# Row numbers one step earlier, and the last expert's end tile by tile, in a mixture-of-experts kernel

## The chip, the core and the metric

The kernel runs on one core of a Trainium2 chip. The metric is the device time of one execution in microseconds (us). The core's engines run side by side and each takes its own instructions in order: PE (TensorE, matrix products), DVE (VectorE), ACT (ScalarE), POOL (GpSimd) and SP, which here only issues transfers. They wait for each other on semaphores that the kernel counts up by hand.

## What is computed

A state-space mixer is followed by a mixture of experts, each inside a layer norm and a residual sum. The part that matters here is the second (8192 tokens of width D = 512, 16 experts, F = 2048, each expert takes the 512 tokens with the highest router probability):

```
probs = softmax(xn @ router.T + bias)
_, idx = top_k(logits.T, 512)              # per expert
xe = xn[idx]                               # gather 512 rows
h = gelu(xe @ fc1.T + b1);  y = h @ fc2.T + b2
output[idx] += y * gates;  gate_sums[idx] += gates
output = where(gate_sums > 0, output / gate_sums, output)
x = x + layernorm(output)
```

## The kernel before

Each float32 product is made of three matmuls: every operand is split into a rounded head and the rest, its tail (two tiles each: `xet`, `w1`, `w2`, `hr`). The experts follow one another on all engines, e = 0 to 15, and each has 16 steps f, one for 128 of the 2048 hidden units. In step f:

- PE does `up(f)` (first layer, 12 matmuls of 128x512) and then `down(f-1)` (second layer, 12 matmuls into the four PSUM banks that hold the output of the expert's CT = 4 tiles of 128 tokens). After the last `up`, `down(14)` and `down(15)` follow.
- ACT does `hidden(f)`: gelu out of PSUM (L1507), then the head of the result (L1509); then the heads of the weights of step f+2 (L1500, L1501).
- DVE does `hidden_tail(f)` (L1602), for which `down(f)` waits (semaphore `h_tail`), then the tails of the weights of step f+2 (L1595, L1597) and the two transposes of the weights of step f+3 (L1585, L1589).

The rest is written by hand into numbered steps, between these. For the next expert: PE builds the list of its tokens (L1455, step 1), DVE reads it (steps 1 and 3) and makes the row numbers in `index` (L1613, L1616) at step INDEXED = 5. POOL's `fetch` then gathers the token rows with 16 indirect transfers (L1855, part 0) and the gates with four more (L1839, part 1). At steps 11 to 14, from GATHERED = 11, DVE turns the gathered tokens (L1623), ACT rounds them (`token_heads`, L1514) and DVE makes their tails (`token_tails`, L1636). In each of these steps the turn stands ahead of `hidden_tail(f)`.

For the expert before, e-1, which is finished late (from expert 1 on): its output rows are added to what earlier experts left there (DVE, steps 0 to 2) and written back by POOL (L1863, `write_rows`), and their moments are taken (DVE, steps 2 to 4, the last of it L1712). POOL's `scale_late` (L1868 to L1874, seven small operations, semaphore `l_scaled`) turns the moments into a factor and an offset. ACT's `norm_late` (L1519) applies them at steps 6 and 7, two tiles each. POOL reads the next rows (L1899, `read_rows`, which waits for the norms), adds the result to the residual (L1906, `add_late`) and writes it out (L1913, `write_out`). Rows that no later expert touches are finished in units of 256 rows, of which an expert takes two or three (`scale_unit`, `add_unit`, L1892). An expert that comes after one with three units has one more `add_unit` ahead of `scale_late`; this holds for experts 5, 8, 12 and 15.

The last expert's end runs through whole: `weigh` of four tiles (L1677), moments of four (L1706, L1712), POOL's seven operations, four norms on ACT (L1519), four additions on DVE (L1824), four writes by POOL (L1913).

## Time and profile before

| | us |
|---|---|
| median of 3 runs | 2504.32 (2499.67 to 2505.85) |
| profiled execution, its time | 2495.41 |
| its span, first to last instruction | 2493.6 |
| busy PE, DVE, POOL, ACT | 2265.3, 1845.3, 1389.9, 1080.9 |
| mean granted clock of TensorE, share of full speed | 0.958 |

The experts take the time from about 1000 us to the end. A wait of an engine is printed in square brackets, with what ended it; the chain of work that ended last alternates in this stretch between PE's matmuls, POOL's gathers and DVE.

### The profile page before, as it was taken

Reading aid. Unit: us, or ns where it says so; the run is one execution under the profiler, and the core shown is the slowest. Engines: PE = TensorE matmul, PEld = TensorE weight load, DVE = VectorE, ACT = ScalarE, POOL = GpSimd, SP = SyncE. Lnnn points to the kernel's source line nnn. Section 1 sums busy time; section 2 is a strip of 40 time slices with the busy share of each in tenths; the row PEclk is TensorE's granted clock in tenths of the full one; section 3 lists DMA queues with packets and bytes.
Section 4 is the critical chain, followed back from the end, with each engine's and each line's share of the span. In section 5 each row is a group of like instructions: output and inputs, shape, how many; then the busy total and the mean of one; then the engine's idle time right before and its main releaser. Section 6 shows DMA issues by size and latency. Waiting matters only on the chain.

```text
span 2493.6 us, 32640 instructions
## 1 busy us (share of the span) xinstructions
PE 2265.3 (91%) x10471; PEld 1794.2 (72%) x10471; DVE 1845.3 (74%) x3308; ACT 1080.9 (43%) x1789; POOL 1389.9 (56%) x1597
## 2 busy tenths in 40 slices
PE   7998999999999701999999999999999999999996
PEld 3477777777777501788887777877878887887875
DVE  6664565565656488668798798898898898898784
ACT  4653323332232200445455455555455455555552
POOL 5621546454454521327568568568667668667653
PEclk9998999999999855999999999999999999999998
DMA  8985344344431150579988979989988998998981
GB/s 284 312 283 204 122 145 139 126 140 141 155 129 69 69 78 26 95 129 171 193 183 176 212 177 183 202 181 190 208 184 171 199 197 183 200 200 172 222 178 62
DMA packets 400213, 417.01 MB, mean 167 GB/s; under 512 B 37520, under 2 KB 304800, under 8 KB 393920
## 3 DMA queue, kind: packets, MB, share of 16 engines
q1 hardware_dynamic: 367568, 332.61, 57.0%
q0 software_dynamic: 29504, 81.23, 12.1%
q10 hardware_dynamic: 2992, 1.32, 0.2%
q8 instruction: 76, 1.25, 0.2%
q14 instruction: 73, 0.60, 0.1%
HBM read 296.99 MB, written 118.08 MB: 166 GB/s over the span
## 4 chain that ended last, share of the span: by engine, by line
PE 22%; DVE 16%; POOL 9%; issue 9%; DMA 4%; ACT 1%; POOLq 0%; ACTq 0%; DVEq 0%; PEldq 0%
PE bank L1427 21%; POOL e_xe L1855 8%; DMA e_xe<-xn,e_idx_part 3%; DVE e_hr L1602 2%; DVE e_w L1597 2%; DVE e_xet L1636 2%; DVE e_w1t L1585 2%; DVE e_w2t L1589 2%; DVE e_w L1595 2%; DVE e_xt L1623 1%; DVE e_share L1686 0%; ACT e_h L1507 0%; DVE e_idx L1616 0%; ACT e_hr L1509 0%; PE bank L1455 0%
## 5 line engine op out<-in xcount | busy, mean ns | idle before, releaser
L1427 PE MATMUL bank<-e_w,e_hr 128*128 128x512 f32 x3072 | 752.9, 395 | 35.8 <-DVE e_hr L1602 34.9
L1427 PE MATMUL bank<-e_xet,e_w 128*128 128x512 f32 x3072 | 737.7, 390 | 3.7 <-DVE e_xet L1636 3.7
L1427 PEld LDWEIGHTS bank<-e_w,e_hr 128*128 128x128 f32 x3072 | 576.5, 189 | 170.3 <-DVE e_hr L1602 50.9
L1427 PEld LDWEIGHTS bank<-e_xet,e_w 128*128 128x128 f32 x3072 | 578.6, 188 | 124.7 <-issue 4.1
L1855 POOL DMA_INDIRECT e_xe<-xn,e_idx_part x240 | 314.5, 1310 | 175.0 <-issue 96.1
L1507 ACT ACTIVATE e_h<-bank,b 128x512 f32<-128x512 f32 x256 | 176.0, 687 | 520.0 <-PE bank L1427 519.3
L821 PE MATMUL bank<-m_xt,w_in 128*128 128x512 f32 x1536 | 374.0, 399 | 6.1 <-DVE m_xt L1004 6.1
L821 PEld LDWEIGHTS bank<-m_xt,w_in 128*128 128x128 f32 x1536 | 288.2, 189 | 74.3 <-DVE m_xt L1004 6.3
L1602 DVE TENSOR_TENSOR e_hr<-e_h,e_hr 128x512 fp32r<-128x512 f32 x256 | 196.9, 769 | 147.8 <-ACT e_hr L1509 147.8
L1500 ACT CAST e_w<-e_w1t 128x512 fp32r<-128x512 f32 x256 | 158.3, 618 | 168.2 <-DVE e_w2t L1589 168.2
L1597 DVE TENSOR_TENSOR e_w<-e_w2t,e_w 128x512 fp32r<-128x512 f32 x256 | 200.9, 785 | 0.0
L821 PE MATMUL bank<-w_out,m_yr 128*128 128x512 f32 x768 | 189.6, 403 | 2.3 <-DVE m_yr L1060 2.2
L1595 DVE TENSOR_TENSOR e_w<-e_w1t,e_w 128x512 fp32r<-128x512 f32 x256 | 184.9, 722 | 0.3
L1585 DVE STREAM_TRANSPOSE e_w1t<-e_w1n 128x512 uint32<-128x512 uint32 x256 | 179.4, 701 | 0.0
L821 PEld LDWEIGHTS bank<-w_out,m_yr 128*128 128x128 f32 x768 | 143.3, 190 | 43.8 <-DVE m_yr L1060 10.4
L1589 DVE STREAM_TRANSPOSE e_w2t<-e_w2n 128x512 uint32<-128x512 uint32 x256 | 170.4, 665 | 0.0
L1509 ACT CAST e_hr<-e_h 128x512 fp32r<-128x512 f32 x256 | 158.9, 621 | 8.1
L1501 ACT CAST e_w<-e_w2t 128x512 fp32r<-128x512 f32 x256 | 157.7, 616 | 0.0
L910 ACT ACTIVATE m_v<-m_v,m_small 128x512 f32<-128x512 f32 x64 | 47.0, 805 | 239.8 <-POOL m_small L960 239.8
L957 POOL TENSOR_SCALAR m_small<-m_mv 128x4 f32<-128x4 f32 x16 | 3.2, 198 | 264.6 <-DVE m_mv L1082 264.6
L1863 POOL DMA_INDIRECT acc<-e_share,e_idx x56 | 56.7, 1012 | 149.2 <-DVE e_share L1686 136.4
L1018 DVE BATCH_NORM_STATS2 m_six<-m_v 128x6 f32<-128x512 f32 x64 | 44.4, 694 | 96.9 <-POOL m_v L963 96.9
(263 smaller groups left out, 3003.6 us busy)
## 6 DMA issues: line engine op xcount, KB each, us to landing
e_w1n<-in_L_ffn_fc_weight_dram SPq DMA_DIRECT2D x256, 256.0 KB, 8.2
e_w2n<-in_L_ffn_fc_weight_dram SPq DMA_DIRECT2D x256, 256.0 KB, 8.7
raw<-decay SPq DMA_DIRECT2D x16, 1088.0 KB, 5.7
acc<-m_zero SPq DMA_DIRECT2D x16, 1056.0 KB, 5.3
e_u_ac<-acc SPq DMA_DIRECT2D x32, 528.0 KB, 8.3
xg<-in_L_attn_x_dram SPq DMA_DIRECT2D x16, 1024.0 KB, 7.4
x_turned<-at_in SPq DMA_DIRECT2D x16, 1024.0 KB, 5.0
at_in<-x_turned SPq DMA_DIRECT2D x16, 1024.0 KB, 5.3
```

The source lines that it names most:

```text
L821: ins = pe.matmul(bank, w, m, start=first_mm and n == 0, stop=last_mm and n == len(ops) - 1)
L1427: ins = pe.matmul(bank, w, m, start=first_mm and n == 0, stop=last_mm and n == len(ops) - 1)
L1500: act.copy(w1[0][:, f % 4], w1t[:, f % 2]).then_inc(w1_head, 1)
L1501: act.copy(w2[0][:, f % 4], w2t[:, f % 2]).then_inc(w2_head, 1)
L1507: act.activation(h[:, f % 2], c.bank[4 + f % 2][:], ACT.Gelu, bias=c.b1[:, e, f:f + 1]).then_inc(h_ready, 1)
L1509: act.copy(hr[0][:, f % 2], h[:, f % 2]).then_inc(h_head, 1)
L1585: dve.transpose(blocks_turned(w1t[:, f % 2]).bitcast(U32), w1n[:, q % 2].rearrange("p (i k) d -> p k i d", k=Q)[:, k].rearrange("p i (c a) ...
L1589: dve.transpose(w2t[:, f % 2].rearrange("p (n b) -> p n b", b=BLK).bitcast(U32), w2n[:, q % 2, :, k * BLK:(k + 1) * BLK].bitcast(U32)).the ...
L1595: dve.tensor_tensor(w1[1][:, f % 4], w1t[:, f % 2], f32(w1[0][:, f % 4]), ALU.subtract).then_inc(w1_tail, 1)
L1597: dve.tensor_tensor(w2[1][:, f % 4], w2t[:, f % 2], f32(w2[0][:, f % 4]), ALU.subtract).then_inc(w2_tail, 1)
L1602: dve.tensor_tensor(hr[1][:, f % 2], h[:, f % 2], f32(hr[0][:, f % 2]), ALU.subtract).then_inc(h_tail, 1)
L1855: pool.indirect_dma_start(out=xe[:, n], out_offset=None, in_=xn_parts, in_offset=at, bounds_check=DT * N - 1).then_inc(xe_in, 16)
```

## The change

The change has two parts. In the first, `index` moves from step 5 to step 4, `fetch` part 0 is issued by POOL ahead of `scale_late` rather than behind it, and `norm_late` moves from steps 6 and 7 to steps 9 and 10. In the second, the last expert's end is done tile by tile: PE does `down(14)` and `down(15)` for one tile, then for the next; DVE takes each tile's moments, adds a variance term made in step 14, and makes the offset; POOL does only the power (the inverse square root), one tile at a time; ACT and DVE apply and add per tile.

```diff
-        LIST_AT, INDEXED, GATHERED = 1, 5, 11
+        LIST_AT, INDEXED, GATHERED = 1, 4, 11
...
+            def last_two(e):
+                for t in range(CT):
+                    for f in (FT - 2, FT - 1):
+                        if t == 0:
+                            pe.wait_ge(h_tail, FT * e + f + 1)
+                            pe.wait_ge(w2_tail, FT * e + f + 1)
+                        ins = three(c.bank[t][:], [([m[:, f % 2, t * P:(t + 1) * P] for m in hr], [w[:, f % 4] for w in w2])],
+                                    False, f == FT - 1)
+                    ins.then_inc(y_done, 1)
...
-                            if f == 6:
+                            if f == 9:
                                 norm_late(e - 1, (0, 1))
-                            if f == 7:
+                            if f == 10:
                                 norm_late(e - 1, (2, 3))
...
-            norm_late(E - 1, range(CT))
+            for t in range(CT):
+                act.wait_ge(l_factors, t + 1)
+                act.activation(yb[:, t], share[:, t, 0:D], ACT.Identity, bias=l_small[:, 4, t:t + 1],
+                               scale=l_small[:, 3, t:t + 1]).then_inc(l_normed, 1)
...
+            def moments_of_last(e, t):
+                dve.wait_ge(y_read, CT * e + t + 1)
+                last_step(dve.bn_stats(l_six[:, t], share[:, t, 0:D]))
+                last_step(dve.bn_aggr(l_mv[:, t], l_six[:, t]))
+                dve.tensor_tensor(l_small[:, 2, t:t + 1], l_mv[:, t, 1:2], l_small[:, 1, t:t + 1], ALU.add).then_inc(l_variance, 1)
...
+                    if final(e):
+                        weigh(e, j, 0)
+                        for t in range(CT):
+                            if t < CT - 1:
+                                weigh(e, j, t + 1)
+                            moments_of_last(e, t)
+                            if t > 0:
+                                offset_of_last(t - 1)
+                            if t > 1:
+                                add_last(e, t - 2)
+                        offset_of_last(CT - 1)
+                        add_last(e, CT - 2)
+                        add_last(e, CT - 1)
...
                 add_unit(e - 1, 2)
+                if not final(e):
+                    fetch(e + 1, 1 - j, 0)
                 if late(e - 1):
                     scale_late(e - 1)
                 if not final(e):
-                    fetch(e + 1, 1 - j, 0)
                     fetch(e + 1, 1 - j, 1)
...
-            scale_late(E - 1)
+            for t in range(CT):
+                pool.wait_ge(l_variance, t + 1)
+                pool.tensor_tensor(l_small[:, 3, t:t + 1], l_small[:, 2, t:t + 1], c.minus_half[:, 0:1], ALU.pow
+                                   ).then_inc(l_scaled, 1)
             write_out(E - 1)
```

POOL, in one of the middle experts, before: the rows written back, the seven operations of `scale_late`, the 16 gathers and the gates.

```order
L1863 DMA acc<-e_share,e_idx 8192x528 x4
L1868 TENSOR_SCALAR e_l_small<-e_share 128x4
L1869 TENSOR_TENSOR e_l_small<-e_l_small 128x4
L1870 TENSOR_SCALAR e_l_small<-e_l_small 128x4
L1871 TENSOR_TENSOR e_l_small<-e_l_small,e_l_mv 128x4
L1872 TENSOR_TENSOR e_l_small<-e_l_small,minus_half 128x4
L1873 TENSOR_TENSOR e_l_small<-e_l_mv,e_l_small 128x4
L1874 TENSOR_SCALAR e_l_small<-e_l_small 128x4
L1855 DMA e_xe<-xn,e_idx_part 128x128 x16
L1839 DMA e_gp<-probs,e_idx 128x16 x4
```

The same place after the change (the line numbers are those of the changed file, and L1915 to L1921 are `scale_late`).

```order
L1910 DMA acc<-e_share,e_idx 8192x528 x4
L1902 DMA e_xe<-xn,e_idx_part 128x128 x16
L1915 TENSOR_SCALAR e_l_small<-e_share 128x4
L1916 TENSOR_TENSOR e_l_small<-e_l_small 128x4
L1917 TENSOR_SCALAR e_l_small<-e_l_small 128x4
L1918 TENSOR_TENSOR e_l_small<-e_l_small,e_l_mv 128x4
L1919 TENSOR_TENSOR e_l_small<-e_l_small,minus_half 128x4
L1920 TENSOR_TENSOR e_l_small<-e_l_mv,e_l_small 128x4
L1921 TENSOR_SCALAR e_l_small<-e_l_small 128x4
L1886 DMA e_gp<-probs,e_idx 128x16 x4
```

The 16 gathers now stand ahead of `scale_late`, and the gates behind it.

ACT, around step 11 of a middle expert, before: the weight heads of step 10, `hidden(11)`, the weight heads of step 11 and the first `token_heads` (out `e_xet`).

```order
L1500 CAST e_w<-e_w1t 128x512 [waits e_h_done,e_w_turned]
L1501 CAST e_w<-e_w2t 128x512
L1507 ACTIVATE e_h<-bank,b 128x512 [waits e_h_tail,e_h_done]
L1509 CAST e_hr<-e_h 128x512 [waits e_h_ready]
L1500 CAST e_w<-e_w1t 128x512 [waits e_h_done,e_w_turned]
L1501 CAST e_w<-e_w2t 128x512
L1514 ACTIVATE e_xet<-e_xt,nw 128x512 [waits e_xe_turned]
```

The same place after the change.

```order
L1533 ACTIVATE e_yb<-e_share,e_l_small 128x512 [waits e_l_scaled]
L1533 ACTIVATE e_yb<-e_share,e_l_small 128x512
L1521 ACTIVATE e_h<-bank,b 128x512 [waits e_h_tail,e_h_done]
L1523 CAST e_hr<-e_h 128x512 [waits e_h_ready]
L1514 CAST e_w<-e_w1t 128x512 [waits e_h_done,e_w_turned]
L1515 CAST e_w<-e_w2t 128x512
L1528 ACTIVATE e_xet<-e_xt,nw 128x512 [waits e_xe_turned]
```

The second half of `norm_late` (out `e_yb`), which waits for `l_scaled`, now stands between the weight heads of step 10 and `hidden(11)`; the first half stands in the same way between those of step 9 and `hidden(10)`.

DVE at the end of the last expert, before: the last `hidden_tail`, and four operations for each of four tiles.

```order
L1602 TENSOR_TENSOR e_hr<-e_h,e_hr 128x512
L1677 SCALAR_TENSOR_TENSOR e_share<-bank,e_gate,e_share 128x512 x4
L1706 BN_STATS e_l_six<-e_share 128x6 x4
L1712 BN_AGGR e_l_mv<-e_l_six 128x2 x4
L1824 TENSOR_TENSOR e_x1r<-e_x1r,e_yb 128x512 x4
```

The same place after the change, from the last `hidden_tail` to the offset of the first tile.

```order
L1619 TENSOR_TENSOR e_hr<-e_h,e_hr 128x512
L1696 SCALAR_TENSOR_TENSOR e_share<-bank,e_gate,e_share 128x512 x2
L1728 BN_STATS e_l_six<-e_share 128x6
L1729 BN_AGGR e_l_mv<-e_l_six 128x2
L1730 TENSOR_TENSOR e_l_small<-e_l_mv,e_l_small 128x1
L1696 SCALAR_TENSOR_TENSOR e_share<-bank,e_gate,e_share 128x512
L1728 BN_STATS e_l_six<-e_share 128x6
L1729 BN_AGGR e_l_mv<-e_l_six 128x2
L1730 TENSOR_TENSOR e_l_small<-e_l_mv,e_l_small 128x1
L1734 SCALAR_TENSOR_TENSOR e_l_small<-e_l_mv,e_l_small 128x1
```

The moments of a tile now follow the `weigh` of the next, and each tile's variance, offset and addition stand apart.

## Rows read from the trace of the kernel before

A row of a timeline holds the start (us), the duration (us), the engine, the line, the operation, what it writes and reads, and, in brackets, how long the engine was idle before it and what ended that. Where several instructions of one kind follow each other they stand in one row (xN).

**Rows 1.** The page, costliest groups: the matmuls of the second layer and their idle time.

```profile
L1427 PE MATMUL bank<-e_w,e_hr 128*128 128x512 f32 x3072 | 752.9, 395 | 35.8 <-DVE e_hr L1602 34.9
```

**Rows 2.** Who waits for the gathers of line 1855: us in total, times.

```profile
  DVE e_xt L1623: 69.7, 15
```

**Rows 3.** PE timeline: the list matmuls of experts 1, 2 and 14 (start, us).

```profile
1098.09 1.07 PE L1455 MATMUL bank<-e_hot_tok,e_hot_hi 128*128 128x128 bf16 x16
...
1186.59 1.07 PE L1455 MATMUL bank<-e_hot_tok,e_hot_hi 128*128 128x128 bf16 x16
...
2297.58 1.07 PE L1455 MATMUL bank<-e_hot_tok,e_hot_hi 128*128 128x128 bf16 x16
```

**Rows 4.** PE timeline of expert 11: down(10), down(11) and down(13).

```profile
2074.80 2.88 PE L1427 MATMUL bank<-e_w,e_hr 128*128 128x512 f32 x12
...
2083.06 4.54 PE L1427 MATMUL bank<-e_w,e_hr 128*128 128x512 f32 x12 [2.65 <-DVE e_hr L1602]
...
2096.93 3.04 PE L1427 MATMUL bank<-e_w,e_hr 128*128 128x512 f32 x12 [1.07 <-DVE e_hr L1602]
```

**Rows 5.** DVE timeline of expert 11.

```profile
2042.22 0.32 DVE L1712 BATCH_NORM_AGGREGATE e_l_mv<-e_l_six 128x2 f32<-128x6 f32 x4
...
2046.77 0.66 DVE L1613 TENSOR_SCALAR e_idx_part<-e_tokens 32x16 uint32<-32x16 f32 x4
...
2070.93 0.69 DVE L1602 TENSOR_TENSOR e_hr<-e_h,e_hr 128x512 fp32r<-128x512 f32 x1 [0.42 <-ACT e_hr L1509]
...
2081.72 0.71 DVE L1623 STREAM_TRANSPOSE e_xt<-e_xe 128x512 uint32<-128x512 uint32 x1 [6.15 <-DMA e_xe<-xn,e_idx_part]
...
2089.59 6.08 DVE L1636 SCALAR_TENSOR_TENSOR e_xet<-e_xt,nw,e_xet 128x512 fp32r<-128x512 f32 x1
```

**Rows 6.** POOL timeline of expert 11.

```profile
2042.64 0.25 POOL L1868 TENSOR_SCALAR e_l_small<-e_share 128x4 f32<-128x4 f32 x1 [3.37 <-DVE e_l_mv L1712]
...
2045.78 0.20 POOL L1874 TENSOR_SCALAR e_l_small<-e_l_small 128x4 f32<-128x4 f32 x1
...
2048.98 1.17 POOL L1855 DMA_INDIRECT e_xe<-xn,e_idx_part  x1 [3.01 <-DVE e_idx L1616]
...
2074.13 1.01 POOL L1855 DMA_INDIRECT e_xe<-xn,e_idx_part  x1 [0.30 <-issue]
...
2090.07 5.04 POOL L1906 TENSOR_TENSOR e_x1r<-e_x1r,e_yb 128x512 f32<-128x512 f32 x4
```

**Rows 7.** ACT timeline of expert 11: norm_late, and hidden(10).

```profile
2050.09 1.52 ACT L1519 ACTIVATE e_yb<-e_share,e_l_small 128x512 f32<-128x512 f32 x2
...
2069.56 0.69 ACT L1507 ACTIVATE e_h<-bank,b 128x512 f32<-128x512 f32 x1 [3.05 <-PE bank L1427]
```

**Rows 8.** DVE timeline of experts 2 and 12: moments combined, and row numbers.

```profile
1208.88 0.34 DVE L1712 BATCH_NORM_AGGREGATE e_l_mv<-e_l_six 128x2 f32<-128x6 f32 x4
...
1214.33 0.66 DVE L1613 TENSOR_SCALAR e_idx_part<-e_tokens 32x16 uint32<-32x16 f32 x4
...
2138.80 0.33 DVE L1712 BATCH_NORM_AGGREGATE e_l_mv<-e_l_six 128x2 f32<-128x6 f32 x4
...
2142.06 0.66 DVE L1613 TENSOR_SCALAR e_idx_part<-e_tokens 32x16 uint32<-32x16 f32 x4
```

**Rows 9.** Timeline of the last expert's end, all engines.

```profile
2465.95 5.60 PE L1427 MATMUL bank<-e_w,e_hr 128*128 128x512 f32 x24
...
2467.59 0.69 DVE L1602 TENSOR_TENSOR e_hr<-e_h,e_hr 128x512 fp32r<-128x512 f32 x1 [3.42 <-ACT e_hr L1509]
...
2469.55 2.79 DVE L1677 SCALAR_TENSOR_TENSOR e_share<-bank,e_gate,e_share 128x512 f32<-128x512 f32 x4 [1.27 <-PE bank L1427]
...
2472.25 2.46 DVE L1706 BATCH_NORM_STATS2 e_l_six<-e_share 128x6 f32<-128x512 f32 x4
...
2476.40 1.04 POOL L1872 TENSOR_TENSOR e_l_small<-e_l_small,minus_half 128x4 f32<-128x4 f32 x1
...
2480.52 1.48 POOL L1913 DMA_INDIRECT out_dram<-e_x1r,e_idx  x1 [2.51 <-DVE e_x1r L1824]
```

More of the change, by code:

```diff
@@ L1327, in experts @@
                  "xe_in row_in0 row_in1 row_in2 row_in3 rows_ordered rows_turned gp_in xe_turned xe_head xe_tail gate_ready share_ready shared "
-                 "l_in l_added l_preset l_written l_six_done l_stats l_scaled l_normed l_x1_in l_summed l_fixed l_own "
+                 "l_in l_added l_preset l_written l_six_done l_stats l_scaled l_normed l_x1_in l_summed l_fixed l_own l_last l_variance l_factors "
                  "u_in0 u_in1 u_in2 u_six_done u_stats u_scaled u_normed u_summed u_out0 u_out1 u_out2").split()
@@ L1487, in pair @@
                                 fold_list(e + 1)
-                        if f > 0:
+                        if f > 0 and not (final(e) and f == FT - 1):
                             down(e, f - 1)
-                    down(e, FT - 1)
+                    if final(e):
+                        last_two(e)
+                    else:
+                        down(e, FT - 1)
             for i in range(PAIRS):
@@ L1665, in list_of @@
                 dve.scalar_tensor_tensor(tokens[:], lst[:, 0], float(P), lst[:, 1], ALU.mult, ALU.add).then_inc(tokens_ready, 1)
+            last_steps = [0]
             def take_gates(e, j):
@@ L1696, in preset_rows, with last_step, offset_of_last, add_last @@
                 if tiles[-1] == CT - 1:
-                    dve.tensor_tensor(share[:, :, D], share[:, :, D], gate[:, j], ALU.add)
+                    last_step(dve.tensor_tensor(share[:, :, D], share[:, :, D], gate[:, j], ALU.add))
+                    last_step(dve.tensor_scalar(l_small[:, 0], share[:, :, D], 1e-16, EPS ** 0.5, ALU.max, ALU.mult))
+                    last_step(dve.tensor_tensor(l_small[:, 1], l_small[:, 0], l_small[:, 0], ALU.mult))
                     dve.wait_ge(l_preset, CT * (e - LATE + 1))
+            def last_step(ins):
+                ins.then_inc(l_last, 1)
+                last_steps[0] += 1
+                dve.wait_ge(l_last, last_steps[0])
+            def moments_of_last(e, t):
[3 more added lines that the diff above has]
+                dve.tensor_tensor(l_small[:, 2, t:t + 1], l_mv[:, t, 1:2], l_small[:, 1, t:t + 1], ALU.add).then_inc(l_variance, 1)
+            def offset_of_last(t):
+                dve.wait_ge(l_scaled, E - 1 - LATE + t + 1)
+                dve.scalar_tensor_tensor(l_small[:, 4, t:t + 1], l_mv[:, t, 0:1], -1.0, l_small[:, 3, t:t + 1], ALU.mult, ALU.mult
+                                         ).then_inc(l_factors, 1)
+            def add_last(e, t):
+                dve.wait_ge(l_normed, CT * (e - LATE) + t + 1)
+                dve.wait_ge(l_x1_in, 16 * CT * (e - LATE + 1))
+                dve.tensor_tensor(x1r[:, t], x1r[:, t], yb[:, t], ALU.add).then_inc(l_summed, 1)
             def stats_late(e, tiles):
@@ L1809, in pair @@
                             preset_rows(e, j, (2, 3))
-                    if late(e):
+                    if final(e):
+                        weigh(e, j, 0)
[10 more added lines that the diff above has]
+                        add_last(e, CT - 1)
+                    elif late(e):
                         for t in range(CT):
@@ L1817, in _ @@
                 pair(i)
-            for t in range(CT):
-                stats_late(E - 1, (t,))
-            aggr_late(E - 1)
-            for t in range(CT):
-                dve.wait_ge(l_normed, CT * (E - 1 - LATE) + t + 1)
-                dve.wait_ge(l_x1_in, 16 * CT * (E - LATE))
-                dve.tensor_tensor(x1r[:, t], x1r[:, t], yb[:, t], ALU.add).then_inc(l_summed, 1)
         @block.gpsimd
```

2 lines of the change are left out of this document (1 added, 1 removed).

## The prediction

> **What bounds the kernel now.** I read the page first, then the waits of PE, then the timelines of one expert on each engine, and last the end of the program. In the expert stage PE is nearly always busy, and what it waits for is one thing: the tail of the hidden units that DVE makes. The second layer's matmuls stood still for 35.8 us, 34.9 of them for that [rows 1]. DVE in turn stood 69.7 us, in 15 waits, for the gathered tokens of the next expert [rows 2].
>
> How much of the time this is can be read from the list matmuls, one set per expert at a fixed place in PE's order. Expert 1, which finishes nobody late, took 88.50 us from its list to the next (1098.09 to 1186.59). Experts 2 to 13 took 1110.99 us (1186.59 to 2297.58), 92.58 each [rows 3]. So 4.08 us per expert, 49 us in all, is the most that a change of order in these twelve could give.
>
> Expert 11 shows where they go. 24 matmuls last 5.60 us [rows 9] and 12 last 2.88 [rows 4], so 12 take 2.72 and a step (an `up` and a `down`) 5.44. `down(10)` starts on time at 2074.80. `down(11)` is due at 2080.24 and starts at 2083.06, since DVE had waited 6.15 us for the gather until 2081.72 with `hidden_tail(11)` queued behind [rows 4, 5]. Those 12 matmuls then last 4.54 instead of 2.88 us: 1.66 lost to slow matmuls behind the wait. `down(13)` is due at 2091.12 and starts at 2096.93, 5.8 us late in all. The second delay has another cause: POOL's `add_late` runs from 2090.07 to 2095.11, and DVE's `token_tails(1)`, begun at 2089.59, lasts 6.08 us and ends 0.56 after POOL [rows 5, 6]. `hidden_tail(13)` follows it; PE goes on 1.26 us after DVE is free.
>
> **Part one, the row numbers.** At step 4 `index` stands where the combining of the moments stands now. In expert 11 that is 2042.22 instead of 2046.77, 4.55 us earlier [rows 5]. In expert 2 it is 5.45 (1214.33 less 1208.88), and in expert 12, which follows an expert with three units, 3.26 [rows 8]. Of the twelve, five are like expert 2, four like 11, three (5, 8, 12) like 12. The first gather follows the start of `index` by 2.21 us (2048.98 less 2046.77), so in expert 11 it starts at 2044.43. That removes DVE's wait: the tokens land at 2077.2 instead of 2081.7, before DVE asks for them (below). PE cannot get more from this than its 49 us.
>
> The price is on ACT. `scale_late` now stands behind the 16 gathers, which take 26.16 us (2048.98 to 2075.14); they end at 2070.59. The seven operations take 3.34 us (2042.64 to 2045.98) [rows 6], so the factor is there at about 2074.0. ACT reaches its new place for `norm_late` at 2066.51 (2069.56 less the 3.05 it stands idle), and waits 7.5 us. The two norms take 1.52 us [rows 7], and `hidden(10)`, queued behind them, starts at 2075.55 instead of 2069.56, 6.0 us late. `hidden_tail(10)` ends 2.06 us after that start (2069.56 to 2071.62) [rows 5, 7], so at 2077.6, and `down(10)` is due at 2074.80. **PE waits 2.8 us in a place where it waits for nothing now.** In experts like 2 this is 1.9, in those like 12 4.1. If slow matmuls follow, as behind the 2.65 us in expert 11 [rows 4], 1.66 comes on top.
>
> The add moves too. It comes 41.09 us after the first gather, now with `scale_late` (3.41 with its gap) in between: at 2088.93, ending at 2093.97. DVE is free 0.56 later and `down(13)` starts 1.26 after that, at 2095.8, 4.7 us behind 2091.12. The wait at `down(10)`, with or without slow matmuls (2.8 to 4.5), lies inside this: the add decides. Today's expert 11 loses 5.8, so it gains 1.1. By the same sum an expert like 2 loses 3.8 (its add comes 0.9 earlier), one like 12 6.0 (1.3 later). Today the losses are uneven, and an expert whose `hidden_tail(13)` comes out ahead of the add loses little. In the new order it cannot: PE is late by then, and the add comes sooner. The sum over twelve is 5 x 3.8 + 4 x 4.7 + 3 x 6.0 = 56 against 49, so +7; if the four also start like expert 2, since the additions that delay DVE early in an expert depend on how the one before ended, 52, +3. I take **+5**. From both sides: if the add hides nothing and only the new wait is left, 5 x 1.9 + 4 x 2.8 + 3 x 4.1 = 33, that is -16; if wait, slow matmuls and a second wait as today's 1.07 us are all paid in full, 5.8 in each as in today's expert 11, 70, that is +21.
>
> The Trainium skill (SBUF — State Buffer, "Who interferes with whom") says that a DVE instruction with two SBUF inputs and a reading POOL instruction exclude each other for one whole instruction, and whichever starts first has the port. The row of 6.08 us shows otherwise in one point: the DVE operation started 0.48 us before POOL's four additions and still waited for all four. By the rule it would lose one addition (1.26 us) at most.
>
> Costed at nothing: the gates, now behind `scale_late`, are read a step of the next expert later; cover gone, DVE would wait in step 10. SP's order is untouched; what it waits for from POOL (rows written) moves by the add's 1 to 2 us and nothing on PE waits for it. In expert 15, which gathers nothing, `norm_late` comes three steps (16.3 us) later, and with it POOL's reading of the old rows, the add and the reading of the residual. DVE wants the old rows in step 13 and the residual only at the very end. Without that cover the end would wait, up to some 3 us. Experts 0 and 14 I leave as they are.
>
> **Part two, the end.** `hidden_tail(15)` ends at 2468.28. Now `down(14)` (24 matmuls from 2465.95 with `down(15)`) hides it; in the new order PE has three matmuls, 0.68 us, before it waits, so it stands 1.65 us and then does 21 matmuls in 4.76: done at 2473.1 instead of 2471.55 [rows 9]. DVE then works without a gap from the second tile's end at about 2470.5: three more `weigh` at 0.70, four moments at about 0.95 (0.62 for the statistics, the rest small), two offsets at 0.13, one addition at 0.70, together 6.9. The last variance is there at 2477.4. The power takes 1.04 us for four columns; for one I take 0.6, between nothing and 1.04. POOL's first write starts behind it, at about 2478.3 instead of 2480.52 [rows 9], and the four follow as now. **-2.2**, between -3 and 0 (a wait between POOL's powers and DVE could eat it).
>
> **The sum.** +5 - 2.2 = +2.8 on the span of 2493.6. The profiled execution (2495.41 with what lies around the span) was 8.9 faster than the median of 2504.32; on the median the sum makes **2507**. The measurement tells 0.3% (7.5 us) from nothing, so this is no change.
>
> **The rivals.**
>
> *The gain comes through, faster.* The 16 gathers could be issued quicker: each takes at least 1.01 + 0.30 us [rows 6], 16 of them 21.0 instead of 26.2. Then the factor comes 5.2 us sooner, `hidden(10)` is 0.8 late, which `down(10)`, 3.2 us after the end of `hidden_tail(10)` at present (2071.62 to 2074.80), does not feel, and the add lies ahead of DVE's critical step. Of the 49 us about 40 go: 2504 - 40 - 2 = 2462. For it: some gathers do issue at 1.31. Against: the gathers of expert 11 took 26.16 with the same DVE work beside them. 0.13.
>
> *The new wait puts DVE behind, slower.* Behind `hidden_tail(10)` DVE still has a step's work with a unit's moments in it before `hidden_tail(11)`, which by my sum comes only 0.2 us before PE needs it. If it comes late, the wait, the slow matmuls and the add's hold are paid one after the other, as `down(11)` and `down(13)` do today: the 70 above, 2504 + 21 - 2 = 2523. It decides as soon as DVE's step is longer than 5.44. 0.24.
>
> *The add lets DVE in between its four additions.* Then the twelve cost the wait at `down(10)` (33 by the sum above) and slow matmuls in about half of them (10), 43 instead of 49: 2504 - 6 - 2 = 2496. The row of 6.08 us [rows 5] speaks against it, through all four additions. The rule cited above speaks for it. 0.06.
>
> *The row numbers don't come earlier*, because the list is not read in time: `norm_late` would wait 4.5 us more and each expert lose as much, 2550 and above. Between the reading of the list (step 3) and `index` a whole step remains. 0.02.
>
> **Numbers.** My case has 0.55, with a range of its own from 2497 to 2515 (1 us per expert either way). The range 2488 to 2524 leaves out the gain, the lost row numbers and some of my case's edge, under 0.2. Faster (below 2496.8): the gain, half of the third rival and 0.07 of mine, 0.23. Slower (above 2511.8): the second and fourth, and 0.10 of mine, with a little for what I have not seen, 0.33. Same: 0.44.
>
> **What would show it.** Right: DVE's waits for the gather gone; ACT idle 6 to 8 us for POOL ahead of the first norm; PE waiting 2 to 4 us at `down(10)` in experts 2 to 13, and again around the add; the twelve at about 93 us each; the first of the last four writes some 2 us earlier against `hidden_tail(15)`. Wrong: `hidden(10)` on time, or the factor ready by 2067 in expert 11's terms.

## The result and the profile after

The changed kernel took 2476.6 us (median of 5 runs, 2473.9 to 2478.9), the kernel before, beside it on the same chip, 2499.7 (2492.6 to 2505.9). The ratio is 0.9905, with a 95% interval of 0.9885 to 0.9925. The change made the kernel faster by about 1%. The prediction had said no change (2507, range 2488 to 2524), so it was wrong, and the time lies 11 us below its range; 4.6 us of that are the kernel before, which was that much faster here than the 2504.3 from which the prediction started.

The profiled spans are 2493.6 before and 2475.4 after, 18.2 us apart. On the page, PE's wait in the second layer fell from 35.8 us to 27.2 [rows 1]:

```profile
L1427 PE MATMUL bank<-e_w,e_hr 128*128 128x512 f32 x3072 | 746.6, 393 | 27.2 <-DVE e_hr L1619 26.2
```

Who waits for the gathers, which were 69.7 us in 15 waits [rows 2]:

```profile
  DVE e_xt L1640: 3.6, 2
```

DVE's wait for the tokens is nearly gone. ACT now waits for the factor instead; this is from the list of waits (us in total, times, longest):

```profile
ACT e_yb L1533 <- POOL e_l_small L1921: 74.5, 13, 7.3
...
PE bank L1427 <- DVE e_hr L1619: 26.2, 22, 2.4
```

The list matmuls of experts 1, 2 and 14 [rows 3]:

```profile
1097.16 1.07 PE L1466 MATMUL bank<-e_hot_tok,e_hot_hi 128*128 128x128 bf16 x16
...
1185.57 1.07 PE L1466 MATMUL bank<-e_hot_tok,e_hot_hi 128*128 128x128 bf16 x16
...
2282.61 1.07 PE L1466 MATMUL bank<-e_hot_tok,e_hot_hi 128*128 128x128 bf16 x16
```

Experts 2 to 13 took 1097.04 us instead of 1110.99, so 13.95 of the 18.2 us lie there. Another 1.02 lie ahead of expert 2 (1186.59 less 1185.57), 1.65 between the list of expert 14 and the last `hidden_tail`, and 1.58 behind that.

Expert 11, PE: `down(10)`, `down(11)` and `down(13)` [rows 4].

```profile
2066.63 3.02 PE L1427 MATMUL bank<-e_w,e_hr 128*128 128x512 f32 x12 [1.05 <-DVE e_hr L1619]
...
2072.20 2.88 PE L1427 MATMUL bank<-e_w,e_hr 128*128 128x512 f32 x12
...
2084.30 3.04 PE L1427 MATMUL bank<-e_w,e_hr 128*128 128x512 f32 x12 [1.06 <-DVE e_hr L1619]
```

PE waits at `down(10)`, where it waited for nothing, and no longer at `down(11)`. ACT of the same expert, `hidden(4)`, the norm and `hidden(10)` [rows 7]:

```profile
2027.54 0.69 ACT L1521 ACTIVATE e_h<-bank,b 128x512 f32<-128x512 f32 x1 [3.42 <-PE bank L1427]
...
2063.11 1.52 ACT L1533 ACTIVATE e_yb<-e_share,e_l_small 128x512 f32<-128x512 f32 x2 [5.98 <-POOL e_l_small L1921]
2064.53 0.67 ACT L1521 ACTIVATE e_h<-bank,b 128x512 f32<-128x512 f32 x1
```

POOL: first and last gather, first and last operation of `scale_late`, the additions [rows 6].

```profile
2034.25 1.05 POOL L1902 DMA_INDIRECT e_xe<-xn,e_idx_part  x1 [5.14 <-DVE e_idx L1633]
...
2059.20 1.01 POOL L1902 DMA_INDIRECT e_xe<-xn,e_idx_part  x1 [0.30 <-issue]
2060.28 0.26 POOL L1915 TENSOR_SCALAR e_l_small<-e_share 128x4 f32<-128x4 f32 x1
...
2062.87 0.20 POOL L1921 TENSOR_SCALAR e_l_small<-e_l_small 128x4 f32<-128x4 f32 x1
...
2077.45 5.05 POOL L1953 TENSOR_TENSOR e_x1r<-e_x1r,e_yb 128x512 f32<-128x512 f32 x4
```

DVE: the token tails that meet these additions, and `hidden_tail(13)` [rows 5].

```profile
2078.28 4.77 DVE L1653 SCALAR_TENSOR_TENSOR e_xet<-e_xt,nw,e_xet 128x512 fp32r<-128x512 f32 x1
2082.98 0.70 DVE L1640 STREAM_TRANSPOSE e_xt<-e_xe 128x512 uint32<-128x512 uint32 x1
2083.61 0.64 DVE L1619 TENSOR_TENSOR e_hr<-e_h,e_hr 128x512 fp32r<-128x512 f32 x1
```

The end of the program: PE behind the last `hidden_tail`, POOL's last residual read, its four powers and the first write [rows 9].

```profile
2450.97 0.69 DVE L1619 TENSOR_TENSOR e_hr<-e_h,e_hr 128x512 fp32r<-128x512 f32 x1 [3.01 <-ACT e_hr L1523]
...
2451.72 5.05 PE L1427 MATMUL bank<-e_w,e_hr 128*128 128x512 f32 x21 [1.57 <-DVE e_hr L1619]
```

```profile
2450.01 1.01 POOL L1966 DMA_INDIRECT e_x1r<-x,e_idx  x1 [0.31 <-issue]
2455.94 0.59 POOL L2014 TENSOR_TENSOR e_l_small<-e_l_small,minus_half 128x1 f32<-128x1 f32 x1 [4.92 <-DVE e_l_small L1730]
...
2461.03 1.00 POOL L2014 TENSOR_TENSOR e_l_small<-e_l_small,minus_half 128x1 f32<-128x1 f32 x1 [0.69 <-DVE e_l_small L1730]
2462.22 1.57 POOL L1960 DMA_INDIRECT out_dram<-e_x1r,e_idx  x1 [0.18 <-issue]
```

From the end of the last `hidden_tail` to the first write it is 10.56 us (2462.22 less 2451.66) instead of 12.24.

### The profile page after: what moved, and what is told of

The parts are those of the page before. It is cut to its first block, busy times and chain, and to the rows that moved or that the text cites. A ratio compares the mean times of both kernels' runs of the same rounds, so it can differ in the third digit from the quotient of the medians.

```text
span 2475.4 us, 32645 instructions
## 1 busy us (share of the span) xinstructions
PE 2257.7 (91%) x10471; PEld 1788.1 (72%) x10471; DVE 1843.3 (74%) x3318; ACT 1079.6 (44%) x1789; POOL 1384.2 (56%) x1594
## 4 chain that ended last, share of the span: by engine, by line
DVE 23%; PE 17%; POOL 10%; issue 9%; ACT 2%; POOLq 0%; DMA 0%; DVEq 0%; PEldq 0%
PE bank L1427 17%; POOL e_xe L1902 8%; DVE e_w L1614 4%; DVE e_w1t L1602 3%; DVE e_hr L1619 3%; DVE e_w2t L1606 3%; DVE e_w L1612 2%; DVE e_xet L1653 2%; DVE e_share L1705 1%; DVE e_l_six L1748 1%; DVE e_xt L1640 1%; DVE e_u_six L1762 1%; ACT e_h L1521 1%; ACT e_hr L1523 1%; POOL e_l_small L1919 1%
## 5 line engine op out<-in xcount | busy, mean ns | idle before, releaser
L1427 PE MATMUL bank<-e_w,e_hr 128*128 128x512 f32 x3072 | 746.6, 393 | 27.2 <-DVE e_hr L1619 26.2
L1902 POOL DMA_INDIRECT e_xe<-xn,e_idx_part x240 | 308.2, 1284 | 186.9 <-DVE e_idx L1633 95.9
L1619 DVE TENSOR_TENSOR e_hr<-e_h,e_hr 128x512 fp32r<-128x512 f32 x256 | 181.6, 709 | 210.0 <-ACT e_hr L1523 209.9
L1614 DVE TENSOR_TENSOR e_w<-e_w2t,e_w 128x512 fp32r<-128x512 f32 x256 | 226.1, 883 | 0.0
L1612 DVE TENSOR_TENSOR e_w<-e_w1t,e_w 128x512 fp32r<-128x512 f32 x256 | 174.7, 682 | 0.3
```

What stands on the lines that cost most here:

```text
L1427: ins = pe.matmul(bank, w, m, start=first_mm and n == 0, stop=last_mm and n == len(ops) - 1)
L1612: dve.tensor_tensor(w1[1][:, f % 4], w1t[:, f % 2], f32(w1[0][:, f % 4]), ALU.subtract).then_inc(w1_tail, 1)
L1614: dve.tensor_tensor(w2[1][:, f % 4], w2t[:, f % 2], f32(w2[0][:, f % 4]), ALU.subtract).then_inc(w2_tail, 1)
L1619: dve.tensor_tensor(hr[1][:, f % 2], h[:, f % 2], f32(hr[0][:, f % 2]), ALU.subtract).then_inc(h_tail, 1)
L1902: pool.indirect_dma_start(out=xe[:, n], out_offset=None, in_=xn_parts, in_offset=at, bounds_check=DT * N - 1).then_inc(xe_in, 16)
```

## The experiments

Each was timed against the kernel before on the same chip, in five rounds unless said otherwise. The ratios stand with their 95% intervals.

| run | us | ratio to before | experts 2 to 13, us |
|---|---|---|---|
| the change | 2476.6 | 0.9905 (0.9885 to 0.9925) | 1097.0 |
| 1 order part alone | 2480.9 | 0.9931 (0.9916 to 0.9947) | 1100.4 |
| 2 end part alone | 2500.1 | 0.9999 (0.9982 to 1.0015) | |
| 3 row numbers alone | 2498.9 | 0.9998 (0.9980 to 1.0016) | 1119.2 |
| 4 gathers first alone | 2556.0 | 1.0243 (1.0221 to 1.0265) | 1169.2 |
| 5 norms at 10, 11 | 2468.4 | 0.9886 (0.9864 to 0.9907) | 1092.4 |
| 6 add and write in turn | 2477.5 | 0.9916 (0.9894 to 0.9937) | 1098.8 |
| 7 both of these | 2511.5 | 1.0055 (1.0035 to 1.0076) | 1123.0 |
| 8 PE's end as before | 2475.6, one execution | | |
| 9 as 6, preset by tile | 2471.6 | 0.9903 (0.9889 to 0.9916) | 1091.6 |
| 10 as 7, preset by tile | 2473.9 | 0.9910 (0.9897 to 0.9924) | 1089.5 |
| 11 additions 2.5 us later | 2475.0 | 0.9915 (0.9902 to 0.9929) | 1092.3 |
| 12 as 5, PE's end as before | 2467.1 | 0.9885 (0.9870 to 0.9900) | 1090.3 |
| 13 additions one at a time | 2463.3 | 0.9866 (0.9845 to 0.9886) | 1087.0 |
| 14 12 and 13 together | 2461.4 | 0.9855 (0.9835 to 0.9876) | 1081.9 |
| 15 the units' additions too | 2452.7 | 0.9821 (0.9800 to 0.9842) | 1074.2 |
| 16 before, additions one at a time | 2487.6 | 0.9964 (0.9951 to 0.9976) | 1101.6 |
| 17 factor 1.1 us later | 2496.5 | 0.9997 (0.9981 to 1.0012) | 1126.2 |
| 18 as 15, PE's end as changed | 2454.8 | 0.9824 (0.9805 to 0.9842) | 1075.2 |

The last column comes from one profiled execution each; that of run 17 was 14 us slower than the run's median.

### Which part gained

Run 1 is the kernel before with part one, run 2 the changed kernel without it:

```diff
-        LIST_AT, INDEXED, GATHERED = 1, 5, 11
+        LIST_AT, INDEXED, GATHERED = 1, 4, 11
...
+                if not final(e):
+                    fetch(e + 1, 1 - j, 0)
                 if late(e - 1):
                     scale_late(e - 1)
                 if not final(e):
-                    fetch(e + 1, 1 - j, 0)
                     fetch(e + 1, 1 - j, 1)
...
-                            if f == 6:
+                            if f == 9:
...
-                            if f == 7:
+                            if f == 10:
```

> The kernel before with the first part of the change alone (row numbers at step 4, gathers ahead of scale_late, norms at steps 9 and 10); the end as before. Theory A (the gain is made in experts 2 to 13, where POOL's chain came out shorter than I had worked out): 18 to 21 us faster than before, experts 2 to 13 at about 91.4 us from list to list as in the changed kernel. Rival theory B (my sum of +5 for the twelve experts holds on the average of many executions, and the gain is in the last expert's end): no faster than before, 0 to +7 us.

> The kernel before with the second part alone (the last expert's end tile by tile). Theory A: 2 to 3 us faster than before, since the first of the last four writes starts 2 us earlier against the last hidden tail. Theory B: 18 us faster or more.

Part one made nearly all of it. The end part alone cannot be told from nothing, though its profile shows the end shorter by 1.5 us (23.82 from the last `hidden_tail` to the end of the span, 25.32 before).

Runs 3 and 4 take part one apart. Run 3 is before with the first line of the diff above alone, run 4 with the rest of it and step 5 kept.

> The kernel before with the row numbers at step 4 and nothing else, so scale_late stays ahead of the gathers and the norms at steps 6 and 7. The gathers then wait for scale_late: they start about 10 us after hidden(4) instead of 12.1, and 6.7 in the changed kernel. Theory A (PE's loss follows when DVE gets the tokens and when the add comes): half of the DVE waits for the gather go; the add comes 2 us earlier, hidden(10) is on time; 10 to 25 us faster than before. If what matters is that the gathers stand ahead of scale_late: 0 to 8 us faster.

> The kernel before with the gathers ahead of scale_late and the norms at steps 9 and 10, but the row numbers still at step 5. The gathers start at 12.1 us after hidden(4) as before, or 0.5 us sooner where scale_late held them; scale_late comes 5.4 us later than in the changed kernel. Theory A: ACT waits some 11 us for the factor, PE waits 6 to 7 us at down(10) in every one of experts 2 to 13, and the kernel is 30 to 60 us slower than before. If the order of the gathers alone made the gain, it would be 10 us faster.

Neither gains by itself. Run 3 missed: earlier row numbers behind `scale_late` bring the gathers forward by 1.3 us at most in the experts, DVE still waits 56.6 us for them, and PE's waits grew from 34.9 us to 41.0. Run 4 costs 2.4%, since ACT now waits for a factor that comes late; in its list of waits:

```profile
ACT e_yb L1519 <- POOL e_l_small L1874: 141.0, 14, 11.2
```

### What decides `down(13)`

Run 5 takes the new wait at `down(10)` away, run 6 lets each tile's write follow its addition, run 7 is both.

```diff
-                            if f == 9:
+                            if f == 10:
                                 norm_late(e - 1, (0, 1))
-                            if f == 10:
+                            if f == 11:
                                 norm_late(e - 1, (2, 3))
```

```diff
-                    add_late(e - 1)
-                    write_out(e - 1)
+                    pool.wait_ge(l_x1_in, 16 * CT * (e - 1 - LATE + 1))
...
+                    for t in range(CT):
+                        pool.wait_ge(l_normed, CT * (e - 1 - LATE) + t + 1)
+                        pool.tensor_tensor(x1r[:, t], x1r[:, t], yb[:, t], ALU.add).then_inc(l_summed, 1)
+                        pool.wait_ge(l_summed, CT * (e - 1 - LATE) + t + 1)
+                        pool.indirect_dma_start(out=of, out_offset=rows_of(e - 1, t), in_=x1r[:, t], in_offset=None,
+                                                bounds_check=N - 1).then_inc(l_fixed, 16)
```

> The changed kernel with the norms at steps 10 and 11 instead of 9 and 10. ACT then reaches the first norm about when the factor comes, and hidden(10) is on time. Theory A (the add decides: where POOL's add ends, down(13) goes on, whatever PE waited for before): the wait of 1.05 us at down(10) goes, that behind the add grows from 1.05 to 2.2 or so, and the kernel is within 6 us of the changed one. Rival theory C (the wait behind ACT's wait for the factor is a loss of its own): 13 us faster than the changed kernel, the wait behind the add staying at 1.05.

> The changed kernel with POOL's four late additions each followed by the write of its tile, so that POOL holds DVE for 1.26 us four times and not for 5.04 us once. Theory A: the wait of 1.05 us behind the add goes in experts 2 to 13, that at down(10) stays: 12 to 20 us faster than the changed kernel, experts at about 90 us from list to list. Rival theory C: DVE is held as long in all, and the additions catch more than one of its operations: no change, within 5 us.

> Both edits: norms at steps 10 and 11, additions and writes in turn. Theory A: neither wait is left, experts 2 to 13 at 88.5 to 89.5 us, 25 to 35 us faster than the changed kernel (about 2445). Rival theory C: 13 us faster, as the norms alone.

In run 5 the wait at `down(10)` went and a part of it came back behind the additions (1.9 to 2.3 us in four experts, where it was 1.0). Its interval overlaps that of the change. DVE waited 31.7 us for the gathers again in run 5, where it had waited 3.6, and the kernel was no slower, so that wait is not a loss in itself. Runs 6 and 7 missed. The wait at `down(13)` did go, but the additions now end 5 to 8 us later and ACT waits for all four ahead of its preset for the next rows, with `hidden(15)` queued behind. ACT and PE of run 6, expert 11:

```profile
2088.76 1.33 ACT L1552 ACTIVATE e_yb<-e_b,e_gate 128x512 f32<-128x512 f32 x2 [4.35 <-POOL e_x1r L2010]
2090.00 0.66 ACT L1521 ACTIVATE e_h<-bank,b 128x512 f32<-128x512 f32 x1
```

```profile
2092.09 3.06 PE L1427 MATMUL bank<-e_w,e_hr 128*128 128x512 f32 x12 [2.64 <-DVE e_hr L1619]
```

Runs 9 and 10 are 6 and 7 with that wait taken by tile:

```diff
-                need(act, l_summed, CT * (e - LATE))
...
                 for t in tiles:
+                    if e > LATE:
+                        act.wait_ge(l_summed, CT * (e - LATE - 1) + t + 1)
```

> The changed kernel with the late tokens added and written tile by tile (as in the run that did this alone, 2477.5), and ScalarE's preset of the next rows now waits for the sum of its own tile, where it waited for the sums of all four. Theory A: the preset's wait for all four sums (4.35 us in expert 11 of that run) is what ate the gain; TensorE's waits at the last step (0.7 to 2.6 us an expert) go, no wait at down(13) comes back, experts 2 to 13 take 1065 to 1080 us instead of about 1098, and the time is 2450 to 2462. Theory B: the additions that end 5 to 7 us later are themselves too late, or the writes between them hold GpSimd up elsewhere: within 5 us of 2477.

> The same, and the four normalisations one step later, at steps 10 and 11. The same without the preset's own wait by tile took 2511.5. Theory A: with the preset waiting by tile most of these 34 us come back, and the wait at down(10) is gone as well: 2448 to 2470. Theory B: the additions are now 1.3 us later again, so the preset of tiles 2 and 3 still waits for them: 2485 or more, with waits of TensorE at the last step that stay.

Run 10 gave 38 us back against run 7, so the preset's wait was the cause there, though its time lies 4 us above what was expected. Run 9 gave 6 against run 6, where 15 to 27 had been expected: waits of 0.7 us at the last step stayed in most experts, and the one at `down(10)` did.

Run 11 puts two more additions of the same size, into a scratch tile, ahead of the four:

```diff
                     pool.wait_ge(l_normed, CT * (e - LATE) + t + 1)
+                    if t == 0:
+                        for k in range(2):
+                            own.then(pool.tensor_tensor(pad[:], yb[:, 0], yb[:, 0], ALU.add))
```

> The changed kernel with two more additions of the same size on GpSimd (into a scratch tile that nobody reads) right ahead of the four of the late tokens, so that these end some 2.5 us later in each of the thirteen experts that have them. Theory A: the end of the additions sets TensorE's step down(13) one for one, as the wait of 1.0 to 1.1 us behind them in the changed kernel says: 13 times 2.5 makes 33 us, so about 2509; where waits of over 2 us also bring slower matmuls after them, as before the change, up to 2525. Theory B: the additions are off the path and the wait there is an accident of the step: within 8 us of 2477.

This refuted what I had held from the start, that the end of the additions sets `down(13)`. They end 2.6 to 5.1 us later, counted from `hidden(4)`, in the twelve experts, and the kernel is no slower. DVE and POOL of run 11, expert 11:

```profile
2071.18 0.78 DVE L1654 SCALAR_TENSOR_TENSOR e_xet<-e_xt,nw,e_xet 128x512 fp32r<-128x512 f32 x1
2071.89 0.70 DVE L1641 STREAM_TRANSPOSE e_xt<-e_xe 128x512 uint32<-128x512 uint32 x1
2072.52 0.90 DVE L1620 TENSOR_TENSOR e_hr<-e_h,e_hr 128x512 fp32r<-128x512 f32 x1
2073.34 1.78 DVE L1613 TENSOR_TENSOR e_w<-e_w1t,e_w 128x512 fp32r<-128x512 f32 x1
2075.05 1.77 DVE L1615 TENSOR_TENSOR e_w<-e_w2t,e_w 128x512 fp32r<-128x512 f32 x1
...
2077.96 1.82 DVE L1654 SCALAR_TENSOR_TENSOR e_xet<-e_xt,nw,e_xet 128x512 fp32r<-128x512 f32 x1
```

```profile
2070.36 2.51 POOL L1956 TENSOR_TENSOR e_pad<-e_yb 128x512 f32<-128x512 f32 x2
2072.95 6.28 POOL L1957 TENSOR_TENSOR e_x1r<-e_x1r,e_yb 128x512 f32<-128x512 f32 x4
```

The token tails that were held for 4.77 us now take 0.78, beside the scratch additions (`own.then` waits for each of these before the next), and `hidden_tail(13)` (L1620) is done before the four additions have got far. These meet other operations, hold three of them for 1.1 us each, and take 6.28 us themselves. So what costs is a hold over all four with `hidden_tail(13)` behind it. Run 13 tests this by a wait between the additions:

```diff
                     pool.wait_ge(l_normed, CT * (e - LATE) + t + 1)
+                    need(pool, l_summed, CT * (e - LATE) + t)
                     pool.tensor_tensor(x1r[:, t], x1r[:, t], yb[:, t], ALU.add).then_inc(l_summed, 1)
```

> The changed kernel with each of GpSimd's four additions of the late tokens waiting until the one before it is done, so that they no longer run in one piece. Theory A, formed after the run with the additions 2.5 us later: not the end of the additions decides down(13), but that one VectorE operation is held over all four (4.77 us where it takes 0.71) with hidden_tail(13) behind it; a gap between the additions lets it pass after the first, as between the additions that were written in turn (1.03 us there), so hidden_tail(13) starts up to 3.7 us earlier and TensorE's waits of 1.0 to 1.1 us behind the additions go: 9 to 14 us faster, 2463 to 2468. Theory B: the end of the additions decides, and a wait between them only makes them longer: 2477 to 2485. Theory C: a gap of a semaphore's length lets nobody in: within 3 us of 2477, with 4.8 us still at the held operation.

> The kernel before the change, with nothing else than its four additions one at a time. Before the change TensorE waited 1.1 to 2.7 us behind them in the experts, with some slower matmuls after the longer waits, and 1.6 to 2.9 us before down(11), which the additions have no part in. Theory A: the waits behind the additions go, 10 to 20 us faster than 2498. Theory B: no faster than 2495.

Theory A held in both. On the changed kernel it is 13.3 us by the medians, and some 10 by the two ratios, whose intervals just touch, and by experts 2 to 13 (1087.0 for 1097.0). On the kernel before (run 16, the same line there) it is 9.8, a little less than expected. DVE, POOL and PE's `down(13)` of run 13, expert 11:

```profile
2069.54 1.03 DVE L1653 SCALAR_TENSOR_TENSOR e_xet<-e_xt,nw,e_xet 128x512 fp32r<-128x512 f32 x1
2070.50 0.70 DVE L1640 STREAM_TRANSPOSE e_xt<-e_xe 128x512 uint32<-128x512 uint32 x1
2071.13 1.16 DVE L1619 TENSOR_TENSOR e_hr<-e_h,e_hr 128x512 fp32r<-128x512 f32 x1
```

```profile
2068.72 6.43 POOL L1954 TENSOR_TENSOR e_x1r<-e_x1r,e_yb 128x512 f32<-128x512 f32 x4
```

```profile
2074.36 2.88 PE L1427 MATMUL bank<-e_w,e_hr 128*128 128x512 f32 x12
```

The additions end 6.43 us after their start instead of 5.05, and yet `hidden_tail(13)` starts 2.41 us after it (2071.13 less 2068.72) instead of 6.16 (2083.61 less 2077.45). PE waits no more there.

### The size of the chain

Run 17 brings POOL's chain near the length that the prediction had worked out, by one scratch addition between the gathers and `scale_late`:

```diff
                 need(pool, l_normed, CT * (e - LATE))
+                own.then(pool.tensor_tensor(pad[:], yb[:, 0], yb[:, 0], ALU.add))
                 scalars(share[:, :, D], l_mv, lambda k: l_small[:, k]).then_inc(l_scaled, 1)
```

> The changed kernel with one more addition of 128x512 on GpSimd (into a scratch tile that nobody reads) between the 16 gathers and the seven operations that make the factor, 1.3 us. With it the factor comes at about 36.9 us behind hidden(4) in a middle expert, where the prediction had worked it out at 37.1 and the changed kernel has 35.6. Theory A: the prediction failed by the length of this chain alone, and with its length the loss it gave comes true: like experts 8 and 9 of the changed kernel, whose factor comes at 36.9 (4.4 and 4.6 us lost each), all twelve lose 4.4 or more, experts 2 to 13 take 1110 to 1118 us, and the time is 2489 to 2500. Theory B: the additions that come 1.3 us later meet VectorE at another operation and cost less, as in the run that made them 2.5 us later: 2470 to 2484.

The addition took 1.05 us, and in expert 11 the factor came at 36.6 us behind `hidden(4)` instead of 35.5. DVE's two operations beside it there took what they take elsewhere (1.28 and 0.25 us), so it held nothing. Theory A held by the time: 2496.5, and the whole gain is gone (0.9997). It did not hold expert by expert: four lost 2.5 us, four 4.1 to 4.5 and four 5.8 to 11.2. The extra shows at `down(10)`, with waits of 2.1 to 4.8 us in eight of the twelve experts and, behind six of these, slow matmuls. PE of run 17, expert 11:

```profile
2089.57 4.45 PE L1428 MATMUL bank<-e_w,e_hr 128*128 128x512 f32 x12 [2.14 <-DVE e_hr L1620]
```

The slow matmuls are TensorE's clock. Over these 4.45 us, behind a wait of 2.14, the granted clock was 0.64 of full speed in the mean. Over the slowest such group of run 17, 5.49 us in expert 5 behind a wait of 4.77, it was 0.50, the lower of its two levels (1.2 GHz, where full speed is 2.4).

### The end, and versions that beat both

Run 8 undoes only PE's order at the end (`last_two`); 12, 14, 15 and 18 combine:

```diff
-                        if f > 0 and not (final(e) and f == FT - 1):
+                        if f > 0:
                             down(e, f - 1)
-                    if final(e):
-                        last_two(e)
-                    else:
-                        down(e, FT - 1)
+                    down(e, FT - 1)
```

> The changed kernel with PE's last two steps in the old order (down(14) for all tiles, then down(15)), the rest of the end tile by tile. The 1.57 us that PE stands at the end go; DVE has its second tile 0.7 us earlier and works without a gap from there, so the first of the last four writes starts 0.5 to 0.8 us earlier against the end of hidden_tail(15). If PE's order by tile is what makes the end faster, it starts later.

> The two edits that gained by a look each, together: normalisations at steps 10 and 11 (2468.4 alone), and TensorE's last two steps of the last expert in the order of before (0.5 us earlier first write in one profile). If they add up: 2466 to 2469, and 10.0 us from the last hidden tail to the first write instead of 10.56; if not, 2468 to 2472.

> The version with normalisations at steps 10 and 11 and TensorE's end as before (2467.1), with the additions one at a time. Theory A: its waits behind the additions (0.3 to 2.1 us in expert after expert) go as well, and what is left is the waits of 0.4 to 0.9 us later in the expert: 2450 to 2461. Theories B and C: 2464 or more.

> The same, with the pairs of additions that GpSimd does for the tokens of other experts (two of 128x512, beside which VectorE's operations take 3.5 us) one at a time as well. If a held VectorE operation is what costs, the waits of TensorE of about 0.4 us behind these go too: 3 to 8 us faster than the version before it; if these holds lie where VectorE has time, no difference over 3 us.

> The version with all additions one at a time and normalisations at steps 10 and 11 (2452.7), with TensorE's last two steps tile by tile as in the changed kernel: in the profiles of the versions with its end as before the first write came 11.3 us behind the last hidden tail, with the new end 10.55. If that holds here: 0.5 to 1 us faster, 2450 to 2453; the difference is below what the runs can tell, the profile should show it.

Run 15 has one more line, in `add_unit`:

```diff
                         pool.wait_ge(u_normed, UT * u + t + 1)
+                        need(pool, u_summed, UT * u + t)
                         pool.tensor_tensor(u_x[:, s, t], u_x[:, s, t], u_ac[:, s, t, 0:D], ALU.add).then_inc(u_summed, 1)
```

It gave 8.7 us on top of run 14, and the twelve experts take 1074.2 us in its profile, 13.3 over twelve times the 88.41 of expert 1. Its ratio lies clear below that of the change: the best version, with run 18, beside which nothing separates it. Run 14 is just outside what was expected, and its 2 us against run 13 are inside the interval.

The time of run 8 is a single execution and settles nothing. Its profile shows the first write at 10.04 us behind the last `hidden_tail` instead of 10.56, and the seven profiles with PE's new order and the norms at steps 9 and 10 all have 10.55 or 10.56: by that profile the new order of PE costs 0.5 us of what the end part gained. With the norms at steps 10 and 11 it hardly shows: run 5 has 10.70 with the new order, run 12 has 10.65 with the old one. Run 18 missed with 11.46. What moves it in run 18 is another transfer; POOL there:

```profile
2433.62 1.01 POOL L1968 DMA_INDIRECT e_x1r<-x,e_idx  x1 [0.30 <-issue]
2434.66 1.12 POOL L2016 TENSOR_TENSOR e_l_small<-e_l_small,minus_half 128x1 f32<-128x1 f32 x2
```

With the norms one step later expert 15's residual reads come later too, and the powers queue behind the last of them, where in the changed kernel POOL had been idle for 4.92 us. This is the cover that the prediction had named for expert 15, though it had DVE wait for the residual, and here it is POOL's queue that is late.

## Why the prediction was wrong

**What held.** DVE's gather waits went. ACT waits for the factor, 5.98 us in expert 11 (7.5 had been worked out, 6 to 8 expected). PE waits at `down(10)`, by 1.1 us in seven experts, 2.4 in two and not at all in three (2 to 4 had been expected in all), and behind the additions by 1.0 to 1.1 us in eleven. The end came 1.7 us earlier to the first write, for 2.2; PE's new wait there is 1.57 for 1.65, and one power takes 0.55 to 0.59 for 0.6 at first, but 1.00 in the last two tiles.

**The step that failed is the sum over the twelve experts, "I take +5"**: it measured -13.95. The mechanism was there and its size was off, by the length of POOL's chain up to the factor and the additions. Expert 11, counted from `hidden(4)` (2036.92 in the trace of before, 2027.54 after):

| | worked out | after |
|---|---|---|
| first gather | 7.5 | 6.71 |
| end of the 16 gathers | 33.7 | 32.67 |
| factor | 37.1 | 35.5 |
| PE's wait at `down(10)` | 2.8 | 1.05 |
| end of the additions | 57.1 | 54.96 |
| start of `down(13)` | 58.9 | 56.76 |

Two terms make the 2.1 us. First, I put `index` where the moments were combined in the same expert before, which in the experts like 11 and 12 is late because additions delayed DVE early in them. In the new order the first gather comes at 6.6 to 6.7 in all but three of the twelve, as in experts like 2; the alternative that I gave for this (52 instead of 56) had the right sign and was too small. Second, from the first gather to the additions I took 44.5 us (41.09 and 3.41); it is 43.2. Of these 1.3 us the gathers make 0.2, the seven operations with their gap 0.55, and what follows them up to the additions 0.55. The row for the seven operations [rows 6] was a long one, 3.34 us there and 2.79 now. The difference is in the power, before and after:

```profile
2043.82 1.51 POOL L1872 TENSOR_TENSOR e_l_small<-e_l_small,minus_half 128x4 f32<-128x4 f32 x1
```

```profile
2061.47 1.04 POOL L1919 TENSOR_TENSOR e_l_small<-e_l_small,minus_half 128x4 f32<-128x4 f32 x1
```

In the first, DVE's `hidden_tail` and weight tails ran beside it; in the second, DVE stood idle. That they stretched it is likely and was not tested.

The experts lost 1.5 to 2.0 us (three of them), 3.0 to 3.2 (seven) and 4.4 to 4.7 (two) over the 88.41 of expert 1; I had 3.8, 4.7 and 6.0. On the mean that is 3.0 instead of 4.5, and these 1.5 us in each of twelve experts are nearly all that parts +5 from -14. The loss goes with the factor: it came at 34.4 us behind `hidden(4)` in the three, at 35.5 in the seven and at 36.9 in the two, so the 4.7 us that I had for 37.1 were about right for that length, and the length was wrong. Run 17 agrees: with 1.1 us back in the chain, the gain is gone. A part of its loss is slow matmuls at `down(10)`, which the sum had taken to lie inside the later delay.

**Slow matmuls.** PE's waits in the twelve experts fell from 32.1 to 23.6 us (summed over PE's timeline), and the groups of 12 matmuls that lasted over 3.9 us from five, with 8.2 us above the normal duration, to one with 1.6. The granted clock over the five was 0.63 to 0.67, and 0.64 over the one. I charged the old ones to the base of 49 us, and did not credit the new order for being rid of them.

**The link that stood on a coincidence.** "The add decides" gave the right wait for a reason that does not hold in general. Runs 11 and 13 show that the end of the additions alone decides nothing: they ended later in both, and PE waited less. The hold of one DVE operation over all of them decides, when `hidden_tail(13)` is behind it. The prediction read that hold rightly from the row of 6.08 us, and rightly gave the rival that DVE gets in between a small chance for this change, since the four additions still follow each other without a gap.

The Trainium skill (SBUF — State Buffer, "Who interferes with whom") says that whoever issues first gets the pair of SBUF ports that VectorE and GpSimd share "for the whole instruction" and that the other waits. Run 13 agrees, once the additions are apart: the held operation lasts 1.03 us. The row of 4.77 us in the changed kernel does not; the hold went over four instructions.

**The rivals.** The gain through faster gathers (2462) didn't occur in most experts: in expert 11 they took 25.96 us against 26.16. In the three that lost least they took 24.7, and the factor was early enough there that PE did not wait at `down(10)`, which is this rival in part. The wait that puts DVE behind (2523) has its first half in run 17, waits and slow matmuls at `down(10)`, but PE waits nowhere at `down(11)` there. The row numbers did come earlier, with the first gather at 6.71 us instead of 12.06 in expert 11.

## What to carry to other kernels

A chain that is repeated in every expert needs its length from rows that the same chain would show without its old neighbours; 1.1 us in it was worth 20 us here, and both ends of that uncertainty belong in the range. Where POOL's additions run beside a DVE that sets the pace, ask which DVE operation they meet and what is queued behind it, before moving anything: one wait between them gave 10 to 13 us, about half of what this reordering of three engines gave. Earlier row numbers alone gave nothing and gathers first alone cost 2.4%, so half of such a reordering may give nothing or lose.

## What the runs showed of the hardware

DVE's operations with two tiles in SBUF as inputs are held by POOL's additions in two ways. Behind a transpose, such an operation that met running additions stood over all that followed without a gap (4.77 us beside four of them). In run 11, where the subtraction of `hidden_tail(13)` was running when the additions began, DVE's next two lasted 1.78 us each and the additions as a whole 1.2 us longer, so the engines took turns. A subtraction that is already running does not always bring this: in expert 9 of run 17 that of a `hidden_tail`, begun 0.61 us ahead of the additions, lasted 6.16 us, over all four. What makes the one or the other was not settled. Transposes took their 0.67 to 0.70 us beside all of it.

A wait of over 2 us on PE does not always bring slow matmuls. In the changed kernel experts 8 and 9 both waited 2.4 us at `down(10)`; behind it, 12 matmuls took 3.0 us in expert 8, at a granted clock of 1.00, and 4.45 in expert 9, at 0.64 in the mean.
